# A gated cross-attention layer on one core: another order in the iteration, in the last batch and in the ramp, and 24 products of zeros ahead of the keys

## The chip, the core and the metric

The kernel runs on one core of a Trainium2 chip. The metric is the device time of one execution in microseconds (us). Five engines work side by side: PE (TensorE) multiplies, DVE (VectorE), ACT (ScalarE) and POOL (GpSimd) do elementwise work, and SP (SyncE) issues all DMAs. Each engine runs its own list of instructions strictly in the order in which it is written; engines wait for one another only on semaphores.

## What is computed

For 8 batches of 512 queries by 256 features, with 64 context keys each: a layer norm, 16-head cross attention (heads of 16 features) with a mask and one shared projection `Wq` for queries, keys and values, an output projection, a gated residual, a second layer norm, a feed-forward product in 8-bit floats, and a second gated residual.

```python
qh = _split_heads(q @ Wq.T + bq)            # q = layernorm(x); k = v = ctx
kh = _split_heads(k @ Wq.T + bq)
vh = _split_heads(v @ Wq.T + bq)
scores = einsum('bhqd,bhkd->bhqk', qh, kh) / sqrt(DK)
p_attn = softmax(where(mask == 0, -1e9, scores))
att = einsum('bhqk,bhkd->bhqd', p_attn, vh) @ Wo.T + bo
x = x + tanh(g_xattn) * att
y = fp8(layernorm(x) / s_in) @ fp8(kernel / s_k) * (s_in * s_k) + bias
x = x + tanh(g_ffn) * y
```

## The kernel before

All work is done batch by batch, and there is no scheduler: the order of the calls at the end of each engine's block is the order in which that engine works. It has three parts.

**The ramp** takes in the inputs (SP, lines 281 to 307), normalises batch 0 (`first_stats` on DVE, `first_deviation` on POOL, `first_norm` on ACT), projects the keys of all eight batches at once (`project_keys`, line 896), transposes the normalised batch (`z_transpose`, L909), projects the queries (`q_project`, L917), and makes the first scores.

**The loop** has seven iterations; iteration i works on several batches at once: c = i in attention, f = i + 1 in the maxima, g = i + 2 in the query projection, h = i + 3 in the first norm, r = i - 1 in the output projection, t = i - 2 in the feed-forward layer. PE makes the scores twice. `scores_by_query` (L942, L948) has the queries on partitions, so that `row_max` on DVE (L718) can find each query's largest score; `split_max` writes that maximum as two bfloat16 parts, `negmax_transpose` (L955) turns them, and `shift_copy` on ACT (L535) takes them out of PSUM. `scores_by_key` (L969 to L974) has the keys on partitions and subtracts the maximum; `exp` on ACT (L485) makes the probabilities, `weigh_values` (L986) multiplies them by the values beside a column of ones, so that the sums of the softmax come with it. `weighed_copy` (L511, L514) takes both out of PSUM. SP moves the sums to other partitions (`move_denominators`), DVE inverts them (`reciprocals`, L736), SP writes the reciprocals to memory and reads them back widened, and `attend` on POOL (L395) multiplies. Then come `out_project` (L1028), `residual` and `second_stats` on DVE (L751, L810), `second_deviation` on POOL, `second_norm` on ACT (L468), `u_transpose` (L1036), `u_quantise` (L529), `ffn` (L1048), `y_scale` (L540), `add_bias` and `output` on DVE.

PSUM has eight banks: two score buffers of two banks each, and `pv_ps`, `den_ps`, `front_ps` and `rear_ps`. The last of these serves the output projection, the transposes of the second norm and the feed-forward product of three different batches in turn, so `out_project(r, 0)` waits until `y_scale(t, 1)` has read it. Before iteration 0 DVE also prepares the scales and the 8-bit weights of the feed-forward layer (`prepare_scales`, L662 to L675; `prepare_ffn`, L679 to L693).

**The last batch** (c = 7) takes its softmax sums through PE instead of memory (`last_den_transpose`, `last_rden_transpose`) and runs its second half by halves of the queries.

## Time and profile before

| | |
|---|---|
| median of 3 runs | 226.33 us (225.02 to 227.1) |
| the profiled execution | 227.24 us, of which its span is 225.4 us |
| mean granted clock of PE in it | 0.931 of full |
| PE busy | 170.8 us (76%) |
| DVE busy | 128.5 us (57%) |
| ACT busy | 130.2 us (58%) |
| POOL busy | 90.0 us (40%) |
| DMA queue of SP | 18.07 MB, 28.5% of 16 engines' span |

Busy time is the sum of an engine's instructions; the span runs from the first event to the last. The loop begins at 36.15 us of the span, with the first `scores_by_key` of batch 0 on PE, and its seven iterations begin at 36.15, 54.53, 74.25, 94.20, 114.90, 136.00 and 156.58 us; the last batch begins at 176.07 us. A window of PE's granted clock reads 1.00 at 2.4 GHz and 0.50 at 1.2 GHz.

### The profile page before, as it was taken

What the parts mean: (1) busy time and instruction counts of PE and PEld (TensorE: products, weight loads), DVE (VectorE), ACT (ScalarE), POOL (GpSimd) and SP (SyncE); (2) the same over time, 40 slices, a digit from 0 to 9 for tenths busy, and PEclk for the clock granted to TensorE, in tenths of its full rate; (3) what the DMA queues carried; (4) which work ended last, traced back from release to release, by engine and by line L of the source; (5) the groups of instructions that cost most, each with busy time, mean ns of one, the idle gap of its engine ahead of it and who ended that gap; (6) DMA issues with size and microseconds to landing.
All of it is one profiled execution on the core that took longest, in us unless ns stands there. A gap on an engine that the chain in (4) does not pass through costs nothing. (4 is left out here: it accounts for less than half of the span.)

```text
span 225.4 us, 3529 instructions
## 1 busy us (share of the span) xinstructions
PE 170.8 (76%) x1156; PEld 85.5 (38%) x1156; DVE 128.5 (57%) x275; ACT 130.2 (58%) x225; POOL 90.0 (40%) x110
## 2 busy tenths in 40 slices
PE   0586555986978999997997999799968546784851
PEld 0242411342345345524642563365245211253630
DVE  2043789466278727965693697269456700147564
ACT  2332704676775599479937974973695335332352
POOL 0628133470537369067508633490344114004110
PEclk9999975899999999999999999999999958799785
DMA  6989700001241140135016211601340151002005
GB/s 202 264 219 356 177 0 0 4 3 28 59 116 26 28 145 4 34 100 158 13 39 163 85 29 29 186 6 29 91 124 14 34 149 51 0 0 94 0 0 186
DMA packets 17649, 18.28 MB, mean 81 GB/s; under 512 B 4192, under 2 KB 13664, under 8 KB 17632
## 3 DMA queue, kind: packets, MB, share of 16 engines
q1 hardware_dynamic: 17632, 18.07, 28.5%
q8 instruction: 9, 0.15, 0.3%
q14 instruction: 8, 0.07, 0.1%
HBM read 11.57 MB, written 4.42 MB: 71 GB/s over the span
## 5 line engine op out<-in xcount | busy, mean ns | idle before, releaser
L718 DVE TENSOR_REDUCE negmax<-score 128x16 f32<-128x1024 f32 x32 | 38.4, 1222 | 40.8 <-PE score L948 40.8
L485 ACT ACTIVATE probs<-score 128x1024 f32<-128x1024 f32 x32 | 31.0, 1015 | 21.1 <-PE score L974 21.1
L375 POOL TENSOR_SCALAR vare<-mv 128x4 f32<-128x4 f32 x15 | 3.8, 255 | 85.2 <-DVE mv L815 57.7
L917 PE MATMUL front_ps<-zT,wq 128*128 128x512 f32 x64 | 33.1, 641 | 1.6 <-DVE qf L713 0.9
L1028 PE MATMUL rear_ps<-wo,att 128*128 128x256 f32 x112 | 27.2, 386 | 4.8 <-POOL att L395 1.8
L395 POOL TENSOR_TENSOR att<-rden_wide,pv 128x512 f32<-128x512 f32 x14 | 17.5, 1273 | 20.6 <-DMA rden_wide<-rden_scratch 20.6
L1028 PEld LDWEIGHTS rear_ps<-wo,att 128*128 128x128 f32 x112 | 20.5, 190 | 12.4 <-issue 8.2
L460 ACT ACTIVATE z<-x_all,minus_mean,rstd 128x256 f32<-128x256 f32 x32 | 16.5, 594 | 12.2 <-POOL minus_mean L381 12.2
L468 ACT ACTIVATE u<-x_all,minus_mean,rstd 128x256 bf16<-128x256 f32 x28 | 14.5, 588 | 9.9 <-POOL minus_mean L381 9.8
L480 ACT ACTIVATE q_hi<-qf 128x512 fp32r<-128x512 f32 x16 | 10.0, 624 | 17.3 <-DVE qf L713 17.3
L971 PE MATMUL score<-qf,k_pairs 32*128 32x512 f32 x128 | 19.4, 676 | 0.0
L405 POOL TENSOR_TENSOR x_all<-x_all,bo_tg 128x1024 f32<-128x1024 f32 x8 | 19.1, 2384 | 0.0
L948 PE MATMUL score<-k_hi,q_hi 64*128 64x256 f32 x128 | 18.0, 370 | 0.0
L371 POOL TENSOR_SCALAR mbias<-mask_ti 128x512 bf16<-128x512 int32 x8 | 15.6, 1946 | 5.0 <-PE score L974 3.7
L917 PEld LDWEIGHTS front_ps<-zT,wq 128*128 128x128 f32 x64 | 11.3, 197 | 15.9 <-issue 15.0
L942 PE MATMUL score<-cb,mbias 64*128 64x512 bf16 x64 | 12.5, 385 | 6.0 <-ACT probs L485 5.6
L713 DVE TENSOR_SCALAR qf<-front_ps,bq 128x512 f32<-128x512 f32 x16 | 11.8, 739 | 8.6 <-PE front_ps L917 8.6
L377 POOL TENSOR_TENSOR rstd<-vare,minus_half 128x4 f32<-128x4 f32 x15 | 15.9, 1060 | 1.3
L986 PE MATMUL pv_ps<-probs,v_ones 64*32 64x512 f32 x112 | 15.2, 600 | 0.3 <-ACT weighed L514 0.3
L986 PE MATMUL den_ps<-probs,v_ones 64*32 64x512 f32 x112 | 15.2, 601 | 0.0
L756 DVE TENSOR_TENSOR yb<-y,bias_b 128x512 bf16<-128x512 bf16 x14 | 5.2, 397 | 17.2 <-ACT y L540 17.2
L751 DVE SCALAR_TENSOR_TENSOR x_all<-rear_ps,tgate,x_all 128x512 f32<-128x512 f32 x14 | 10.5, 749 | 7.6 <-PE rear_ps L1028 7.5
(103 smaller groups left out, 289.4 us busy)
## 6 DMA issues: line engine op xcount, KB each, us to landing
rden_wide<-rden_scratch SPq DMA_DIRECT2D x14, 256.0 KB
out_dram<-x_all SPq DMA_DIRECT2D x7, 512.0 KB, 5.9
x_all<-in_x_dram SPq DMA_DIRECT2D x1, 2560.0 KB, 15.4
mask_ti<-in_mask_t_dram SPq DMA_DIRECT2D x16, 128.0 KB, 5.3
pv<-weighed SPq DMA_DIRECT2D x56, 32.0 KB, 2.0
x_all<-in_x_dram SPq DMA_DIRECT2D x3, 512.0 KB, 7.0
ctxT<-in_ctx_t_dram SPq DMA_DIRECT2D x1, 512.0 KB, 6.3
out_dram<-x_all SPq DMA_DIRECT2D x2, 256.0 KB, 2.1
```

The costliest lines, as they stand in the source:

```text
L371: pool.tensor_scalar(mbias[p][:], mask_ti[p][:], 0.0, MASKED, ALU.is_equal, ALU.mult).then_inc(mt_ready, 1)
L377: pool.tensor_tensor(result[:], first[:], minus_half[:], ALU.pow).then_inc(result_done, 1)
L395: pool.tensor_tensor(att[:, m], rden_wide[:, m], pv[r % 2][:, m], ALU.mult).then_inc(att_ready, 1)
L405: pool.tensor_tensor(x_all[:, f], x_all[:, f], bo_tg[:].unsqueeze(1).broadcast_to((P, TILES, D)), ALU.add).then_inc(xres_ready, 1)
L460: ins = nc.scalar.activation(z[:, n], x_all[:, e, n], ACT.Identity, bias=minus_mean[:, n:n + 1], scale=rstd[:, n:n + 1])
L485: nc.scalar.activation(probs[:, 2 * g:2 * g + 2], score[g % 2][:, :].rearrange("p (a s) -> p a s", a=2), ACT.Exp, scale=float(DK) ** -0.5) ...
L718: nc.vector.tensor_reduce(negmax[:, n], score[n % 2][:, :].rearrange("p (h j) -> p h j", h=H), AX_X, ALU.max, negate=True).then_inc(max_do ...
L917: ins = mm(front_ps[:, :], wq[:, k, m * P:(m + 1) * P], zT[:, k], start=(k == 0), stop=(k == HALVES - 1))
L948: ins = mm(dst, q_hi[rows, m, q_cols], k_hi[p][rows, m].rearrange("p i j -> p (i j)"), start=False, stop=(m == 1))
L971: mm(dst[j], k_pairs[p][pairs[j], m].rearrange("p h j -> p (h j)"), qf[p][pairs[j], m], start=False, stop=False)
L986: ins = mm((pv_ps, den_ps)[q][32 * j:32 * j + 32, :], v_ones[c % 2][rows, pair], probs[rows, pair], start=True, stop=True)
L1028: ins = mm(dst, att[:, m, t * P:(t + 1) * P], wo[:, m], start=(m == 0), stop=(m == HALVES - 1))
```

## The change

- **Ramp.** Batch 0's input comes as two halves, the keys of batch 0 apart from the other seven batches' keys, the masks of batch 0 ahead of the bfloat16 constants (`cb`), and `wo` behind the input of batch 2. DVE normalises batch 0 (`first_z`) instead of ACT. PE first runs 24 products of a tile of zeros, whose result nobody reads, then projects the keys of batch 0 alone, and the rest of the keys between the first scores. The two query projections of batch 0 write two banks, and ACT takes the rounded queries straight from PSUM.
- **Iteration.** On PE, `u_transpose` stands ahead of the first `scores_by_query` and the second `weigh_values` ahead of the third; on ACT the copies of the weighed values move forward, and `first_norm(2)` moves from the ramp into iteration 0; on DVE `reciprocals` stands ahead of the residual, `residual(r, 1)` ahead of the outputs, and the scales and weights of the feed-forward layer are prepared in iteration 0; on POOL `second_deviation` stands ahead of `add_output_bias`. SP stores the reciprocals with two DMAs instead of four.
- **Last batch.** The two halves of the heads have PSUM banks, sums and reciprocals of their own, the bank assignments of the last two batches differ, and the order is new on PE, ACT and DVE.

The diff, cut to its core:

```diff
+        first_zt = front_ps, rear_ps
+        first_q = pv_ps, den_ps
+        first_keys = score[1][:, 0:2 * KEYS].rearrange("p (m j) -> p m j", m=2)
...
+        last_pv = pv_ps[:, :], score[0][:, 0:S]
+        last_den = den_ps[:, :], score[0][:, S:2 * S]
+        last_dent = front_ps[:, :], score[1][:, 0:S]
+        last_rden = den_ps[:, :], score[1][:, S:2 * S]
+        last_wo = score[0][:, 0:S], score[0][:, S:2 * S]
...
+        wo_dst = [(rear_ps[:, :], rear_ps[:, :])] * (B - 2) + [(front_ps[:, :], pv_ps[:, :])]
...
+            for h in range(2):
+                sp.dma_start(x_all[:, 0, 2 * h:2 * h + 2],
+                             x[0, 2 * h * P:2 * (h + 1) * P].rearrange("(t p) d -> p t d", p=P)).then_inc(x0_loaded[h], 16)
+            sp.dma_start(ctxT[:, :, 0:KEYS], keys_by_k[:, :, 0:KEYS]).then_inc(ctx0_loaded, 16)
             sp.dma_start(wq[:], wq_t.rearrange("(k p) n -> p k n", p=P)).then_inc(wq_loaded, 16)
-            sp.dma_start(ctxT[:], ctx_t.rearrange("(k p) n -> p k n", p=P)).then_inc(ctx_loaded, 16)
...
+            load_mask(0)
             sp.dma_start(cb[:], const_b16).then_inc(c_loaded, 16)
-            load_mask(0)
+            load_x(1, x_loaded[1])
+            sp.dma_start(ctxT[:, :, KEYS:], keys_by_k[:, :, KEYS:]).then_inc(ctx_loaded, 16)
...
-            sp.wait_ge(z_ready, 1)
             load_x(2, x_loaded[2])
+            sp.dma_start(wo[:], wo_t.rearrange("(k p) n -> p k n", p=P)).then_inc(w_loaded, 16)
...
+                for q in range(2):
+                    sp.dma_start(rden_dram[q:H:2].rearrange("j (c t) -> j c t", c=8), rden_rows[q:P:2]).then_inc(rden_stored, 16)
...
-                add_output_bias(i)
                 if has(t):
                     second_deviation(t)
+                add_output_bias(i)
...
+            def first_q_high(m):
+                act.wait_ge(q_done, m + 1)
+                act.wait_ge(c_loaded, 16 * C_LOADS)
+                nc.scalar.activation(q_hi[:, m], first_q[m][:, :], ACT.Identity, bias=bq[:, m:m + 1]).then_inc(qhi_ready, 1)
...
+            def rest_of_keys(m):
+                act.wait_ge(kt_done, m + 1)
+                for a in range(2):
...
-            first_norm(0)
             zt_copy(0, 0)
-            zt_copy(0, 1)
-            keys_twice()
-            q_high(0, 0)
-            gates()
-            q_high(0, 1)
-            first_norm(1)
+            first_q_high(0)
+            first_q_high(1)
             values_with_ones(0)
             key_pairs(0)
+            first_norm(1)
+            rest_of_keys(0)
             zt_copy(1, 0)
+            rest_of_keys(1)
             zt_copy(1, 1)
-            first_norm(2)
             shift_copy(0)
+            gates()
...
+                if i == 0:
+                    first_norm(2)
...
+                weighed_copy(c, 0, 0)
+                weighed_copy(c, 0, 1)
                 if has(t):
                     u_quantise(t)
-                weighed_copy(c, 0, 0)
-                weighed_copy(c, 0, 1)
                 if has(g):
                     zt_copy(g, 0)
+                weighed_copy(c, 1, 0)
+                weighed_copy(c, 1, 1)
                 if has(t):
                     y_scale(t, 0)
-                weighed_copy(c, 1, 0)
                 if has(g):
                     zt_copy(g, 1)
                 if has(t):
                     y_scale(t, 1)
-                weighed_copy(c, 1, 1)
...
-            last_pv_copy(0)
             exp(c, 3)
             u_quantise(t)
+            last_pv_copy(0)
+            last_spread_reciprocals(0)
             y_scale(t, 0)
+            last_pv_copy(1)
+            last_spread_reciprocals(1)
             y_scale(t, 1)
-            last_den_copy()
-            last_pv_copy(1)
-            last_spread_reciprocals(0)
-            last_spread_reciprocals(1)
             second_norm(r)
             u_quantise(r)
+            last_u_quantise(0)
             y_scale(r, 0)
+            last_u_quantise(1)
             y_scale(r, 1)
-            last_u_quantise(0)
-            last_u_quantise(1)
...
+                dve.wait_ge(rstd_done, 1)
+                for n in range(TILES):
+                    nc.vector.tensor_scalar(z[:, n], x_all[:, 0, n], mv[:, n, 0:1], rstd[:, n:n + 1], ALU.subtract,
+                                            ALU.mult).then_inc(z0_ready, 1)
...
+            nc.vector.memset(warm[:], 0.0).then_inc(warm_ready, 1)
             first_stats(0)
-            add_key_bias(0)
-            add_key_bias(1)
+            first_z()
+            first_key_bias()
+            first_zt_copy()
...
-            prepare_scales()
             q_float(1, 0)
-            prepare_ffn()
...
+                q_float(f, 1)
                 if has(h):
                     first_stats(h)
-                q_float(f, 1)
...
+                reciprocals(c)
+                if i == 0:
+                    prepare_scales()
+                    prepare_ffn()
...
-                reciprocals(c)
...
+                if has(r):
+                    residual(r, 1)
+                    second_stats(r, 1)
                 if has(t):
                     output(t, 0)
                     output(t, 1)
-                if has(r):
-                    residual(r, 1)
-                    second_stats(r, 1)
...
+            last_den_copy(0)
+            last_reciprocals(0)
+            last_den_copy(1)
+            last_reciprocals(1)
+            last_attend(0)
+            residual(r, 0)
+            last_attend(1)
+            second_stats(r, 0)
             add_bias(t, 0)
-            add_bias(t, 1)
-            residual(r, 0)
-            second_stats(r, 0)
-            last_reciprocals()
             residual(r, 1)
             second_stats(r, 1)
-            output(t, 0)
-            output(t, 1)
-            last_attend(0)
-            last_attend(1)
+            add_bias(t, 1)
             last_residual(0)
             last_norm_stats(0)
+            output(t, 0)
             last_residual(1)
             last_norm_stats(1)
+            output(t, 1)
+            last_second_norm(0)
+            last_second_norm(1)
             add_bias(r, 0)
-            last_second_norm(0)
+            output(r, 0)
             add_bias(r, 1)
-            last_second_norm(1)
-            output(r, 0)
             output(r, 1)
...
+            def project_first_keys():
+                pe.wait_ge(wq_loaded, 16)
+                pe.wait_ge(ctx0_loaded, 16)
...
+            def project_rest_of_keys(m):
+                pe.wait_ge(ctx_loaded, 16)
                 if m == 0:
-                    pe.wait_ge(wq_loaded, 16)
-                    pe.wait_ge(ctx_loaded, 16)
+                    pe.wait_ge(ztcopy_ready, 2)
+                else:
+                    pe.wait_ge(qf_ready, 2)
+                    pe.wait_ge(qhi_ready, 2)
...
+                if r == B - 2:
+                    if h == 0:
+                        pe.wait_ge(last_rden_ready, 1)
+                    else:
+                        pe.wait_ge(last_pv_copied, 1)
+                elif h == 0:
...
-            project_keys(0)
-            z_transpose(0, 0)
-            project_keys(1)
-            z_transpose(0, 1)
+            pe.wait_ge(warm_ready, 1)
+            for n in range(24):
+                mm(score[0][:, 0:S], warm[:, 0:P], warm[:], start=True, stop=True)
+            project_first_keys()
+            first_z_transpose()
             q_project(0, 0)
             q_project(0, 1)
             v_transpose(0)
             scores_by_query(0, 0)
             scores_by_query(0, 1)
+            project_rest_of_keys(0)
+            scores_by_query(0, 2)
+            project_rest_of_keys(1)
+            scores_by_query(0, 3)
             z_transpose(1, 0)
-            scores_by_query(0, 2)
             z_transpose(1, 1)
-            scores_by_query(0, 3)
...
-                scores_by_query(f, 0)
                 if has(t):
                     u_transpose(t)
+                scores_by_query(f, 0)
                 if has(g):
                     z_transpose(g, 0)
                 scores_by_query(f, 1)
+                weigh_values(c, 1)
                 scores_by_query(f, 2)
                 if has(t):
                     ffn(t, 0)
-                weigh_values(c, 1)
                 if has(g):
                     z_transpose(g, 1)
+                scores_by_query(f, 3)
                 if has(t):
                     ffn(t, 1)
-                scores_by_query(f, 3)
...
+            scores_by_key(B - 1, 1)
+            last_weigh_values(0)
+            last_weigh_values(1)
+            last_weigh_values(2)
             u_transpose(t)
-            last_weigh_values(0)
-            scores_by_key(B - 1, 1)
-            last_weigh_values(1)
+            last_weigh_values(3)
+            last_den_transpose(0)
             ffn(t, 0)
+            last_den_transpose(1)
+            last_rden_transpose(0)
             ffn(t, 1)
-            last_weigh_values(2)
-            last_weigh_values(3)
             out_project(r, 0)
-            last_den_transpose()
+            last_rden_transpose(1)
             out_project(r, 1)
-            last_rden_transpose(0)
-            last_rden_transpose(1)
...
+            last_ffn_project(0)
             last_u_transpose(1)
-            last_ffn_project(0)
```

How the lists stand now, at three places. The first is DVE around iteration 0, where the weights of the feed-forward layer (`wf...`) are made. Before, with the last of them, then `q_float(1, 1)`, the maxima of batch 1, `reciprocals(0)` and `q_float(2, 0)` (`qf`):

```order
L693 TENSOR_TENSOR wf_q<-wf,pv 128x512
L701 BN_STATS stats<-x_all 128x6 x4
L706 BN_AGGR mv<-stats 128x2 x4
L713 TENSOR_SCALAR qf<-front_ps,bq 128x512
L718 TENSOR_REDUCE negmax<-score 128x16 x4
L726 CAST negmax_b<-negmax 128x16x16
L729 TENSOR_TENSOR negmax_b<-negmax,negmax_b 128x16x16
L736 RECIPROCAL rden_rows<-den_rows 128x64
L713 TENSOR_SCALAR qf<-front_ps,bq 128x512
L701 BN_STATS stats<-x_all 128x6 x4
L706 BN_AGGR mv<-stats 128x2 x4
```

Of the change, from the last of the scales to the queries of batch 2 (its `x2` is `q_float(2, 0)` and `q_float(2, 1)`):

```order
L717 TENSOR_SCALAR sc<-sc 128x1
L721 TENSOR_SCALAR wf_f<-wf,sc 128x512
L723 TENSOR_SCALAR wf_c<-wf_f 128x512
L724 TENSOR_SCALAR wf_8h<-wf_f 128x512
L726 CAST wf<-wf_c 128x512
L727 TENSOR_SCALAR wf_f<-wf_8h 128x512
L729 TENSOR_SCALAR wf_c<-wf_8h 128x512
L731 SCALAR_TENSOR_TENSOR wf_e<-wf_c,wf_f 128x512
L735 TENSOR_TENSOR wf_q<-wf,wf_e 128x512
L757 TENSOR_SCALAR qf<-front_ps,bq 128x512 x2
L745 BN_STATS stats<-x_all 128x6 x4
L750 BN_AGGR mv<-stats 128x2 x4
```

The weights stood ahead of `q_float(1, 1)`; now they stand between `reciprocals(0)`, whose row is eight above the first shown, and `q_float(2, 0)`.

The second is ACT in an iteration, from the second pair of `exp` (`probs`) to the last use of the copies; `v_ones` is `values_with_ones`, `u` is `u_quantise`, `pv` and `weighed` are the `weighed_copy` of each half, `zT` is `zt_copy`, `y` is `y_scale`. Before:

```order
L485 ACTIVATE probs<-score 128x1024 x2
L565 ACTIVATE v_ones<-front_ps 64x8x16 x2
L529 ACTIVATE u<-rear_ps,sc 128x1024
L511 ACTIVATE pv<-pv_ps 128x512
L514 ACTIVATE weighed<-den_ps 128x512
L475 ACTIVATE zT<-front_ps 128x512
L540 ACTIVATE y<-rear_ps,sc 128x512
L511 ACTIVATE pv<-pv_ps 128x512
L475 ACTIVATE zT<-front_ps 128x512
L540 ACTIVATE y<-rear_ps,sc 128x512
L514 ACTIVATE weighed<-den_ps 128x512
```

And of the change:

```order
L518 ACTIVATE probs<-score 128x1024 x2
L598 ACTIVATE v_ones<-front_ps 64x8x16 x2
L548 ACTIVATE pv<-pv_ps 128x512
L551 ACTIVATE weighed<-den_ps 128x512
L562 ACTIVATE u<-rear_ps,sc 128x1024
L503 ACTIVATE zT<-front_ps 128x512
L548 ACTIVATE pv<-pv_ps 128x512
L551 ACTIVATE weighed<-den_ps 128x512
L573 ACTIVATE y<-rear_ps,sc 128x512
L503 ACTIVATE zT<-front_ps 128x512
L573 ACTIVATE y<-rear_ps,sc 128x512
```

The first pair of copies moved ahead of `u_quantise`; of the second pair the `weighed` one moved from behind the last `y_scale` to ahead of the first.

The third is PE in the last batch, after the first `scores_by_key`. Before, from `u_transpose` of batch 5 (`rear_ps<-cb,u`) over the first weighing (`last_v_blk` the values, `cf` the ones of the sums), the second `scores_by_key` and the second weighing to the feed-forward product of batch 5:

```order
L1036 MATMUL rear_ps<-cb,u 128x128 x8
L1001 MATMUL pv_ps<-probs,last_v_blk 32x512 x2
L1007 MATMUL den_ps<-probs,cf 32x512 x2
L969 MATMUL score0<-mbias1,cb 128x512 x2
L969 MATMUL score1<-mbias1,cb 128x512 x2
L971 MATMUL score0<-qf1,k_pairs1 128x512 x2
L971 MATMUL score1<-qf1,k_pairs1 128x512 x2
L974 MATMUL score0<-shift1,cb 128x512 x2
L974 MATMUL score1<-shift1,cb 128x512 x2
L1001 MATMUL pv_ps<-probs,last_v_blk 32x512 x2
L1007 MATMUL den_ps<-probs,cf 32x512 x2
L1048 MATMUL rear_ps<-wf_q,u8 128x256 x8
```

And of the change, from the end of the second `scores_by_key`:

```order
L1049 MATMUL score0<-shift1,cb 128x512 x2
L1049 MATMUL score1<-shift1,cb 128x512 x2
L1076 MATMUL pv_ps<-probs,last_v_blk 32x512 x2
L1080 MATMUL den_ps<-probs,cf 32x512 x2
L1076 MATMUL pv_ps<-probs,last_v_blk 32x512 x2
L1080 MATMUL den_ps<-probs,cf 32x512 x2
L1076 MATMUL score0<-probs,last_v_blk 32x512 x2
L1080 MATMUL score0<-probs,cf 32x512 x2
L1114 MATMUL rear_ps<-cb,u 128x128 x8
L1076 MATMUL score0<-probs,last_v_blk 32x512 x2
L1080 MATMUL score0<-probs,cf 32x512 x2
L1087 MATMUL front_ps<-cf,den0 128x128 x4
```

The second `scores_by_key` no longer stands behind `u_transpose`, and the third and fourth weighing write into the score buffer.

## Rows read from the trace of the kernel before

**Rows 1.** Timeline of the ramp: start us, us, engine, line, operation [idle before <-releaser]

```profile
8.22 3.75 PE L896 MATMUL score<-ctxT,wq 128*128 128x512 f32 x4 [8.22 <-DMA ctxT<-in_ctx_t_dram]
...
8.32 2.07 ACT L460 ACTIVATE z<-x_all,minus_mean,rstd 128x256 f32<-128x256 f32 x4 [6.33 <-POOL minus_mean L381]
...
16.06 1.98 PE L917 MATMUL front_ps<-zT,wq 128*128 128x512 f32 x4 [0.69 <-ACT zT L475]
...
22.45 0.39 PE L942 MATMUL score<-cb,mbias 64*128 64x512 bf16 x2 [0.16 <-ACT q_hi L480]
...
27.58 1.22 DVE L718 TENSOR_REDUCE negmax<-score 128x16 f32<-128x1024 f32 x1 [0.18 <-PE score L948]
...
33.45 2.07 ACT L460 ACTIVATE z<-x_all,minus_mean,rstd 128x256 f32<-128x256 f32 x4 [5.83 <-POOL minus_mean L381]
...
36.15 1.04 PE L969 MATMUL score<-mbias,cb 64*128 64x512 bf16 x4 [3.21 <-ACT shift L535]
```
**Rows 2.** Busy time by stretch: PE, PEld, DVE, ACT, POOL, granted clock, DMA share, GB/s

```profile
36.00:41.00 5.00, 4.85 (x18) 1.64 (x19) 4.79 (x14) 1.87 (x4) 0.00 (x0) 0.52 0.01 2
```
**Rows 3.** Timeline, the scales, the feed-forward weights and iteration 0 to 1

```profile
31.24 0.13 DVE L662 RECIPROCAL sc<-scale_in 128x2 f32<-128x2 f32 x1
...
32.23 0.20 DVE L675 TENSOR_SCALAR sc<-sc 128x1 f32<-128x1 f32 x1
...
33.38 2.35 POOL L405 TENSOR_TENSOR x_all<-x_all,bo_tg 128x1024 f32<-128x1024 f32 x1
...
33.65 2.37 DVE L679 TENSOR_SCALAR att<-wf,sc 128x512 f32<-128x512 bf16 x1
...
36.05 0.43 DVE L681 TENSOR_SCALAR att<-att 128x512 f32<-128x512 f32 x1
...
38.84 0.69 DVE L693 TENSOR_TENSOR wf_q<-wf,pv 128x512 bf16<-128x512 fp8e4 x1
...
54.53 0.61 PE L969 MATMUL score<-mbias,cb 64*128 64x512 bf16 x4
...
56.45 1.94 ACT L485 ACTIVATE probs<-score 128x1024 f32<-128x1024 f32 x2 [0.40 <-PE score L974]
```
**Rows 4.** Timeline of PE, places in iterations 1 to 6

```profile
68.60 1.99 PE L1028 MATMUL rear_ps<-wo,att 128*128 128x256 f32 x8 [1.83 <-POOL att L395]
...
74.25 0.60 PE L969 MATMUL score<-mbias,cb 64*128 64x512 bf16 x4
...
88.44 1.97 PE L1028 MATMUL rear_ps<-wo,att 128*128 128x256 f32 x8 [0.36 <-ACT y L540]
...
123.58 0.39 PE L942 MATMUL score<-cb,mbias 64*128 64x512 bf16 x2 [1.40 <-ACT probs L485]
...
136.00 0.60 PE L969 MATMUL score<-mbias,cb 64*128 64x512 bf16 x4
...
140.00 0.61 PE L969 MATMUL score<-mbias,cb 64*128 64x512 bf16 x4 [0.20 <-ACT probs L485]
...
156.58 0.60 PE L969 MATMUL score<-mbias,cb 64*128 64x512 bf16 x4
```
**Rows 5.** Timeline of the last batch

```profile
176.07 0.60 PE L969 MATMUL score<-mbias,cb 64*128 64x512 bf16 x4
...
183.39 1.03 PE L1036 MATMUL rear_ps<-cb,u 128*128 128x128 bf16 x8 [5.43 <-ACT u L468]
...
186.22 1.04 PE L969 MATMUL score<-mbias,cb 64*128 64x512 bf16 x4
...
207.49 2.07 ACT L468 ACTIVATE u<-x_all,minus_mean,rstd 128x256 bf16<-128x256 f32 x4 [4.08 <-POOL minus_mean L381]
...
212.45 0.61 PE L1036 MATMUL rear_ps<-cb,u 128*128 128x128 bf16 x8
...
222.08 0.75 DVE L804 SCALAR_TENSOR_TENSOR x_all<-last_yb,tgate,x_all 128x512 f32<-128x512 bf16 x1
```
**Rows 6.** DMA issues of the first 40 us: KB each, us from issue to landing

```profile
cb<-in_const_b_dram SPq DMA_DIRECT2D x1, 128.0 KB, 5.6
```

220 lines of the change are left out of this document (123 added, 97 removed).

## The prediction

> **What bounds the kernel now.** I read the timeline in three stretches, because no engine is busy for more than 76% of the span, so that what counts is which wait ends last at each place.
>
> *Ramp, 0 to 36.15.* PE starts at 8.22, when the last keys land, and its first four records of 512 columns take 3.75 us, those at 16.06 take 1.98: it starts at half rate. The first scores of batch 0 stand at 22.45, the last of their four maxima ends at 28.80 (27.58 + 1.22), and then the kernel stands nearly still until 36.15: ACT's `shift_copy`, which releases PE there, is behind `first_norm(2)`, which waited 5.83 us for its statistics and ran from 33.45 for 2.07 [rows 1]. PE idles, and its granted clock falls to 0.52 (1.2 GHz for nearly all of it) between 36 and 41 [rows 2].
>
> *Loop, 36.15 to 176.07.* Seven iterations of 18.38, 19.72, then four from 74.25 to 156.58, 20.58 each in the mean, and one of 19.49 [rows 3 to 5]. PE is nearly full, but for waits: 1.40 for ACT's third `exp` at 123.58, 0.36 before `out_project(r, 0)` for `y_scale` at 88.44, 0.20 at 140.00 for the first `exp` pair [rows 4].
>
> *Last batch, 176.07 to 222.83* (222.08 + 0.75), 46.8 us, with 2.6 more for the last store up to 225.4. PE idles 5.43 before `u_transpose` of batch 5, which waits for a norm; the second `scores_by_key` of the last batch is behind it and starts at 186.22, 10.15 after the first, where the loop needs 4.0 (140.00 - 136.00) [rows 4, 5].
>
> **The change part by part.** I write T0 to T7 for the starts of the seven iterations and of the last batch.
>
> *Ramp.* The transposes of batch 0 now wait for the constants (cb), not for all keys. cb landed 5.6 after its issue [rows 6], issued sixth; now it is ninth, behind the half input, the few keys and the masks, some 0.5 to 0.6 each: issued near 4.9, landed between 9.2 and 10.5; I take 9.8. The norm of batch 0 is no later: ACT began it at 8.32 [rows 1], and DVE needs fewer of POOL's steps. From 9.8: eight transposes (estimate 1.2), copies on ACT and DVE side by side (0.9 with the hop), two projections without a copy between (1.98 each, overlapping by 0.2: 3.7), rounding on ACT (0.75): scores at 16.35 instead of 22.45. Then four maxima of 1.22, with 0.7 for `q_float(0, 1)` ahead of them and 0.9 lost to the rest of the keys on PE between the scores: 22.85 against 28.80. `split_max`, the turn and `q_project(1, 0)` (1.98) end at 26.2, and `shift_copy` is no longer behind `first_norm(2)`. **T0 26.2, a gain of 9.95**, of which some 4 are the moved norm and the half clock.
>
> The 24 products of zeros: no row shows one. Below, at 0.2 us (half the 0.39 of two bfloat16 records at 22.45), they take 4.7; above, at the 0.94 of a cold record at 8.22, 22.5 [rows 1]. They are single bfloat16 records, like those at 22.45, so I take some ten at 0.4 and the rest at 0.2, from 1.1 to 8.5. That lies under the wait for cb, so it costs nothing; at the upper bound it would cost 14. If they don't lift the clock, two projections run at 3.75 instead of 1.98: 3.5 more.
>
> *Iteration 0.* It took 18.38. In 36 to 41 PE did 4.85 us of work at 0.52 [rows 2], about 2.3 more than at full rate. Without that, and with `first_norm(2)` (2.07) now between its exps, which were waited for only in part (0.5): 16.8.
>
> *Iteration 1.* It took 19.72, 1.83 of them a wait of PE for `attend` at 68.60 [rows 4], which should end, as the reciprocals now go out earlier: 17.9. But `prepare_scales` and `prepare_ffn` move in front of `q_float(2, 0)`. Eight small operations from 31.24 to 32.43; then eight from 33.65 to 39.53, the first of 2.37 us beside POOL's 33.38 to 35.73, the second, of the same size, 0.43 [rows 3]. POOL has nothing to do in the new place, so I take 0.45: 1.2 + 4.0 = 5.2. `reciprocals(0)` follows `split_max` and ends, behind it, the turn and `q_project(2, 0)` on PE being still to come, some 1.6 before T1 (estimate), so the weights end at T1 + 3.6, `q_float(2, 0)` at T1 + 4.4. Behind it on ACT stand `q_high(2, 0)` and then `exp(1, 0)`, and for those PE's second `scores_by_key`. exp began at T1 + 1.92 (56.45) [rows 3] and now begins at T1 + 5.2: 3.3 later. Its cover in the ramp (ACT's wait for batch 2) is gone. 17.9 + 3.3 = **21.2**. The two iterations: 38.0 against 38.1.
>
> By the Trainium skill, page "SBUF — State Buffer", section "SBUF: two separate sides", DVE in its fast mode and POOL lock each other out for a whole instruction; the 2.37 beside 0.43 [rows 3] agrees. If `add_output_bias` met the weights again, its rule would make the sum 1.9 more.
>
> *Iterations 2 to 5.* DVE's `residual(r, 1)` no longer waits behind 1.4 us of outputs, so the second norm is ready as the exps end, and the 1.40 at 123.58 goes. But `out_project(r, 0)` waits for the second `y_scale`, and on ACT one more copy (0.6) now stands ahead of it. In iteration 2, which had no such stall, `out_project` began at T2 + 14.19 (88.44 - 74.25) [rows 4]; now at 14.8. 19.95 + 0.6 = 20.6, against a mean of 20.58: **no change**. Iteration 6 keeps the stall's gain, as it has no front copies: 18.7, a gain of 0.8.
>
> *Last batch.* `scores_by_key` of both halves at once: the second at T7 + 4.0, 6.1 earlier than 10.15. The four weighings follow the exps; `residual(6, 1)` and its statistics end near T7 + 20.6, after `out_project(6, ...)` at 13.9 to 18.4 (two of 1.97 with a transpose between). `second_norm(6)` starts at T7 + 22.7, against 31.42 (207.49 - 176.07) [rows 5]. From its end (209.56) to the end of the last DVE record were 13.27, of which 2.9 was a wait of `u_transpose`, at 212.45, for PE's output projection [rows 5]; that wait is gone, but `add_bias`, `y_scale` and halves interleave, and PE has little to do before it, so that I take 12.4: 22.7 + 2.1 + 12.4 = **37.2 against 46.8, a gain of 9.6**.
>
> *Sum.* 9.95 + 0.1 + 0 + 0.8 + 9.6 = 20.4: a span of 205.0 instead of 225.4. The profiled execution took 227.24, 0.9 above the median of the runs; I subtract from the median: 226.3 - 20.4 = **206**.
>
> **The rivals.**
>
> *A, the sum holds* (203 to 210): 0.55.
>
> *B, the loop gains as well.* If the copy ahead of `y_scale` is hidden behind PE's own work, each of iterations 2 to 5 loses its stall: up to 1.4 each, 5.6 in all: 200. For it speaks that PE is fuller; against it the 0.36 of rows 5, which shows that `y_scale` is waited for already. 0.15.
>
> *C, the clock falls in new waits.* PE idles some 3.3 us in iteration 1, and in the last batch around the second norm. One fall costs 2.3 [rows 2]; three of them 7: 213. 0.15. By the Trainium skill, page "TensorE: Matmul & The Clock Gate", section "HAM oscillation — how this bites in real kernels", bursts of products parted by waits fall back to half rate each time; the trace agrees in the ramp, where 0.52 follows PE's wait [rows 2].
>
> *D, the last batch is bound by DVE.* Its list there is one queue, where a copy, two reciprocals, two products and two residuals stand in a fixed order, and one late item holds all. If half of the 9.6 is lost: 211. 0.10.
>
> *E, slower.* The second `weigh_values` now stands ahead of the third `scores_by_query` and waits for a copy by ACT; DVE's maxima, the turn and the next iteration's scores follow. If that copy came 3 us late in all seven iterations, 21 us would go and the gain with them: 227 or more. It decides from 2.9 per iteration. Against it: the copy moved forward on ACT too, ahead of `u_quantise`. 0.03.
>
> *F, no change within 1%* (about what a measurement of this kernel can tell from no change): ramp and last batch would both have to keep their length though their named waits go, or the products of zeros take their upper bound and C comes on top. 0.02.
>
> **How the numbers follow.** The predicted time is that of A, 206. A, most of B, C and D lie in 199 to 213, which leaves out the rest of B (199 and below), of C, E and F, under 2 in 10. Faster by over 1%: A to D, 0.95; within 1%: 0.02; slower: 0.03.
>
> **What would show it.** In the profile after: the first `scores_by_key` near 26 and the first scores near 16; the zeros ending before cb lands; a wait of 3 us of ACT for DVE in iteration 1, behind eight operations on the weights; iterations 2 to 5 of 20 to 21 us with PE's wait at the first `scores_by_query` gone and one at `out_project(r, 0)` of about 1; the last batch of 37 us with the second `scores_by_key` 4 us after the first. The prediction is wrong if cb or the zeros hold the transposes beyond 11, if the loop's period leaves 19.5 to 21.5, or if the last batch takes over 41.

## The result, and the profile after

The changed kernel takes 210.1 us (median of 4 runs, 208.8 to 211.6) against 226.7 us of the kernel before in the same comparison (median of 4 runs, 225.0 to 231.1): a ratio of 0.929, 95% interval 0.920 to 0.939. The prediction was 206, with a range of 199 to 213. The profiled execution took 210.6 us, of which its span is 208.8 us. In experiment 6 below three of four executions were over 1.5% longer than the fourth, so that kernel is compared by stretches at the full clock, not by its time.

The page of the kernel after, the row of the granted clock in 40 slices of 5.2 us:

```profile
PEclk9999999995899999999999999999999999999555
```

PE is busy for 170.9 us, against 170.8 before, in a shorter span; 7.68 of them are the zeros. The clock has two low places: the slice from 47 to 52 us, and the last three.

I use one table for all kernels. It has the start of each iteration, which is the first `scores_by_key` of it in the timeline of PE, turned into lengths; "last" is from the start of the last batch to the end of the span.

| | T0 | i0 | i1 | i2 | i3 | i4 | i5 | i6 | last |
|---|---|---|---|---|---|---|---|---|---|
| before | 36.15 | 18.38 | 19.72 | 19.95 | 20.70 | 21.10 | 20.58 | 19.49 | 49.3 |
| predicted | 26.2 | 16.8 | 21.2 | 20.6 | 20.6 | 20.6 | 20.6 | 18.7 | 39.8 |
| after | 26.19 | 16.97 | 23.80 | 20.35 | 21.10 | 21.10 | 21.10 | 20.06 | 38.1 |

**Ramp.** Timeline of the kernel after (start us, us, engine, line, operation, how often, and in brackets the idle time before it and what ended it), answering to [rows 1]:

```profile
1.18 7.68 PE L1169 MATMUL score<-warm 128*128 128x512 bf16 x24 [1.18 <-DVE warm L865]
...
9.53 0.28 PE L969 MATMUL front_ps<-cf,z 128*128 128x128 f32 x1
...
11.36 1.98 PE L989 MATMUL pv_ps<-zT,wq 128*128 128x512 f32 x4 [0.79 <-DVE zT L699]
...
15.84 0.39 PE L1015 MATMUL score<-cb,mbias 64*128 64x512 bf16 x2 [0.56 <-ACT q_hi L508]
...
26.19 0.61 PE L1044 MATMUL score<-mbias,cb 64*128 64x512 bf16 x4
```

The zeros end at 8.86, the keys' products (8.69 to 9.69) and the transposes follow without a wait, and the projection takes 1.98 instead of the 3.75 of the first products before, the keys'. The first scores stand at 15.84, batch 0 enters the loop at 26.19.

**Iteration 1**, answering to [rows 3], DVE, ACT and PE of the kernel after:

```profile
47.20 0.75 DVE L757 TENSOR_SCALAR qf<-front_ps,bq 128x512 f32<-128x512 f32 x1
...
47.98 0.63 ACT L513 ACTIVATE q_hi<-qf 128x512 fp32r<-128x512 f32 x1 [5.31 <-DVE qf L757]
48.09 3.75 PE L989 MATMUL front_ps<-zT,wq 128*128 128x512 f32 x4 [3.05 <-DVE qf L757]
48.52 1.92 ACT L518 ACTIVATE probs<-score 128x1024 f32<-128x1024 f32 x2
```

Busy time of PE, PEld, DVE, ACT and POOL, granted clock, DMA share and GB/s from 46 to 52 us of the same kernel:

```profile
46.00:52.00 6.00, 3.91 (x6) 1.31 (x8) 2.03 (x4) 2.46 (x3) 0.00 (x0) 0.57 0.52 132
```

The weights end at 47.28, `q_float(2, 0)` runs in the same moment, and ACT and PE had waited 5.31 and 3.05 us for it. `exp` starts 5.36 after T1 (43.16). Then PE works at half rate (0.57): its projection takes 3.75.

**Iterations 3 to 5.** One of them, by DVE, POOL, ACT and PE, answering to [rows 4]:

```profile
89.15 1.38 DVE L809 SCALAR_TENSOR_TENSOR x_all<-yb,tgate,x_all 128x512 f32<-128x512 bf16 x2
...
89.32 0.63 POOL L399 TENSOR_SCALAR vare<-mv 128x4 f32<-128x4 f32 x1 [8.38 <-DVE mv L862]
90.04 1.39 POOL L401 TENSOR_TENSOR rstd<-vare,minus_half 128x4 f32<-128x4 f32 x1
...
92.07 2.09 ACT L496 ACTIVATE u<-x_all,minus_mean,rstd 128x256 bf16<-128x256 f32 x4 [0.90 <-POOL minus_mean L405]
...
94.43 0.61 PE L1114 MATMUL rear_ps<-cb,u 128*128 128x128 bf16 x8
95.73 0.39 PE L1015 MATMUL score<-cb,mbias 64*128 64x512 bf16 x2 [0.69 <-ACT probs L518]
...
101.95 0.69 ACT L573 ACTIVATE y<-rear_ps,sc 128x512 bf16<-128x512 f32 x1 [0.36 <-PE rear_ps L1128]
...
102.79 1.97 PE L1106 MATMUL rear_ps<-wo,att 128*128 128x256 f32 x8 [0.87 <-ACT y L573]
```

PE's wait of 1.40 for the third `exp` has become 0.68 to 0.69, with `u_transpose` (94.43) now ahead of it. There is a wait of 0.87 before `out_project(r, 0)`, near the 0.96 predicted, and ahead of it ACT's second `y_scale` (101.95) waits 0.36 for PE's `ffn(t, 1)`, which now stands behind the last `scores_by_query`. What the prediction did not have is the norm's wait of 0.90: the two outputs of DVE now run beside POOL's second deviation, whose addition takes 0.63 and whose power 1.39. In iteration 2, which has no outputs yet, the same two take 0.23 and 1.04.

**Last batch**, answering to [rows 5]:

```profile
174.67 0.61 PE L1044 MATMUL score<-mbias,cb 64*128 64x512 bf16 x4 [2.11 <-ACT probs L518]
...
192.47 2.08 ACT L496 ACTIVATE u<-x_all,minus_mean,rstd 128x256 bf16<-128x256 f32 x4 [7.48 <-POOL minus_mean L405]
...
194.61 1.04 PE L1114 MATMUL front_ps<-cb,u 128*128 128x128 bf16 x8 [3.04 <-ACT u L496]
...
205.57 0.75 DVE L851 SCALAR_TENSOR_TENSOR x_all<-last_yb,tgate,x_all 128x512 f32<-128x512 bf16 x1
```

The second `scores_by_key` follows the first by 4.0 us (10.15 before), `second_norm(6)` stands at T7 + 21.8 (31.42 before), and DVE ends at 206.32.

### The profile page after: what moved, and what is told of

Same layout as the page of the kernel before. It is cut to its first block and busy times, and to the rows that moved or that the text cites. A ratio compares the mean times of both kernels' runs of the same rounds, so it can differ in the third digit from the quotient of the medians.

```text
span 208.8 us, 3610 instructions
## 1 busy us (share of the span) xinstructions
PE 170.9 (82%) x1192; PEld 88.4 (42%) x1192; DVE 128.8 (62%) x283; ACT 127.8 (61%) x222; POOL 94.0 (45%) x110
## 5 line engine op out<-in xcount | busy, mean ns | idle before, releaser
L399 POOL TENSOR_SCALAR vare<-mv 128x4 f32<-128x4 f32 x15 | 5.5, 368 | 87.0 <-DVE mv L862 65.4
L989 PE MATMUL front_ps<-zT,wq 128*128 128x512 f32 x56 | 29.3, 647 | 3.3 <-DVE qf L757 3.0
L1106 PE MATMUL rear_ps<-wo,att 128*128 128x256 f32 x96 | 23.2, 385 | 5.1 <-ACT y L573 4.4
L1106 PEld LDWEIGHTS rear_ps<-wo,att 128*128 128x128 f32 x96 | 17.7, 190 | 11.0 <-issue 8.9
L496 ACT ACTIVATE u<-x_all,minus_mean,rstd 128x256 bf16<-128x256 f32 x28 | 14.6, 592 | 12.1 <-POOL minus_mean L405 12.0
L513 ACT ACTIVATE q_hi<-qf 128x512 fp32r<-128x512 f32 x14 | 8.7, 625 | 18.2 <-DVE qf L757 18.2
L1021 PE MATMUL score<-k_hi,q_hi 64*128 64x256 f32 x128 | 18.7, 371 | 0.0
L1046 PE MATMUL score<-qf,k_pairs 32*128 32x512 f32 x128 | 18.7, 654 | 0.0
L757 DVE TENSOR_SCALAR qf<-front_ps,bq 128x512 f32<-128x512 f32 x14 | 10.5, 749 | 12.6 <-PE front_ps L989 12.6
L401 POOL TENSOR_TENSOR rstd<-vare,minus_half 128x4 f32<-128x4 f32 x15 | 17.3, 1154 | 1.3
L503 ACT ACTIVATE zT<-front_ps 128x512 f32<-128x512 f32 x15 | 9.0, 602 | 10.5 <-PE front_ps L969 8.5
L488 ACT ACTIVATE z<-x_all,minus_mean,rstd 128x256 f32<-128x256 f32 x28 | 14.5, 592 | 0.0
L798 DVE SCALAR_TENSOR_TENSOR x_all<-rear_ps,tgate,x_all 128x512 f32<-128x512 f32 x12 | 8.9, 742 | 8.5 <-PE rear_ps L1106 8.5
```

The lines of the kernel that those rows point to most:

```text
L401: pool.tensor_tensor(result[:], first[:], minus_half[:], ALU.pow).then_inc(result_done, 1)
L496: ins = nc.scalar.activation(u[:, n], x_all[:, t, n], ACT.Identity, bias=minus_mean2[:, n:n + 1], scale=rstd2[:, n:n + 1])
L989: ins = mm(dst[:, :], wq[:, k, m * P:(m + 1) * P], zT[:, k], start=(k == 0), stop=(k == HALVES - 1))
L1021: ins = mm(dst, q_hi[rows, m, q_cols], k_hi[p][rows, m].rearrange("p i j -> p (i j)"), start=False, stop=(m == 1))
L1046: mm(dst[j], k_pairs[p][pairs[j], m].rearrange("p h j -> p (h j)"), qf[p][pairs[j], m], start=False, stop=False)
L1106: ins = mm(dst, att[:, m, t * P:(t + 1) * P], wo[:, m], start=(m == 0), stop=(m == HALVES - 1))
```

## The experiments

All start from the changed kernel; the times are medians, the ratios against the kernel before.

**1. Without the zeros.**

```diff
-            pe.wait_ge(warm_ready, 1)
-            for n in range(24):
-                mm(score[0][:, 0:S], warm[:, 0:P], warm[:], start=True, stop=True)
```

> The changed kernel (210.1 us) without the 24 products of zeros; nothing else. In its profile the zeros ran from 1.18 to 8.86 and the products of the first keys followed at 8.69, the transposes at 9.53. Theory (the zeros raise PE's clock and hold the keys some 2 us): without them the keys start near 6.4, the transposes near 8.3 (z is done at 8.16), but PE is at half rate: the two query projections take 3.75 each instead of 1.98 and 1.88, first scores near 18.5 instead of 15.84, first scores_by_key near 29.5 instead of 26.19: 213 to 214 us. Rival (the keys and transposes would lift the clock by themselves, the zeros are in the way): transposes 1.2 earlier, all else as it was, first scores_by_key near 25.0: 209 us.

211.9 us, ratio 0.937 (0.928 to 0.946). Timeline of PE without the zeros:

```profile
8.51 0.47 PE L969 MATMUL front_ps<-cf,z 128*128 128x128 f32 x1 [0.66 <-DMA cb<-in_const_b_dram]
...
11.26 3.78 PE L989 MATMUL pv_ps<-zT,wq 128*128 128x512 f32 x4 [0.78 <-DVE zT L699]
...
18.79 0.39 PE L1015 MATMUL score<-cb,mbias 64*128 64x512 bf16 x2 [0.56 <-ACT q_hi L508]
...
44.20 3.21 PE L989 MATMUL front_ps<-zT,wq 128*128 128x512 f32 x4
```

The transposes begin 1.02 earlier, at half rate; the projections take 3.78 and 3.17, the first scores come at 18.79 instead of 15.84, and T0 is 29.12: 2.9 later. So the zeros are worth 2.9 at T0, though they hold up the transposes by a microsecond (2.4 to 3.7 against all the kernels below with 24 zeros, whose T0 lies between 25.46 and 26.68). The difference at the end is smaller. Behind a wait of 2.11 the projection at 44.20 ran at half rate (3.21), so that iteration 0 took 18.22, where the changed kernel has the same wait of 2.11 and kept its clock; DVE's work on the weights went on meanwhile, `exp` came at T1 + 3.99, and iteration 1 took 20.40.

**2. The weights in one gap.** `prepare_scales` ahead of iteration 0's first maximum, `prepare_ffn` ahead of iteration 1's.

```diff
                 if has(h):
                     first_stats(h)
+                if i == 0:
+                    prepare_scales()
+                if i == 1:
+                    prepare_ffn()
                 row_max(f, 0)
...
                 reciprocals(c)
-                if i == 0:
-                    prepare_scales()
-                    prepare_ffn()
```

> The changed kernel with the work on the feed-forward weights taken out of the place behind the reciprocals of iteration 0: prepare_scales goes into VectorE's wait ahead of the first maximum in iteration 0, prepare_ffn into the same wait in iteration 1 (VectorE waited 1.74 and 2.18 us there). In the changed kernel the first exp pair of iteration 1 began at T1 + 5.36 and the iteration took 23.80. Theory (those 5.06 us of work stand ahead of q_float(2, 0), q_high and exp behind it, and the fall of PE's clock behind the wait costs some 2 more): exp at about T1 + 2, iteration 1 of 18.5, though the maxima of iteration 1 come some 1.8 later: 18.5 to 20 us; in all 205 to 207 us, granted clock 0.9 or more from 43 to 52. Rival 1 (PE's clock falls there for another reason): only 3.3 less, 206.8 us, clock still near 0.5 in one slice. Rival 2 (the wait is passed on to PE's next wait for VectorE's maxima): under 1 us, 209 to 210 us.

206.4 us, ratio 0.910 (0.901 to 0.919). ACT, POOL and PE in iteration 1, which begins at 43.64:

```profile
45.56 1.94 ACT L518 ACTIVATE probs<-score 128x1024 f32<-128x1024 f32 x2 [0.40 <-PE score L1050]
...
50.51 1.46 POOL L401 TENSOR_TENSOR rstd<-vare,minus_half 128x4 f32<-128x4 f32 x1
...
55.12 0.39 PE L1016 MATMUL score<-cb,mbias 64*128 64x512 bf16 x2 [0.84 <-DVE negmax L762]
...
55.73 2.49 POOL L422 TENSOR_TENSOR att<-rden_wide,pv 128x512 f32<-128x512 f32 x2
...
58.27 1.99 PE L1107 MATMUL rear_ps<-wo,att 128*128 128x256 f32 x8 [1.39 <-POOL att L422]
```

`exp` starts at T1 + 1.92, as in the kernel before, and the clock stays up. But the iteration takes 20.28, more than the theory's 18.5 to 20, and the rows give two reasons: PE waits 0.84 for a maximum, which stands behind the weights on DVE, and 1.39 for `attend`, the wait that the prediction had called ended. Part of the second is made by the weights too. Beside them POOL's deviation and mask bias, which stand ahead of `attend`, take 5.3 us (the power 1.46); in experiment 9, away from the weights, they take 3.7 (1.04), and `attend` starts 10.5 after T1 instead of 12.1.

**3. The weights in three pieces.** `prepare_ffn(0)` holds its first three operations, the next piece three, the last two.

```diff
+                if i == 0:
+                    prepare_scales()
+                    prepare_ffn(0)
                 q_float(f, 1)
                 if has(h):
                     first_stats(h)
+                if i < 2:
+                    prepare_ffn(i + 1)
                 row_max(f, 0)
...
```

> The changed kernel with prepare_scales and prepare_ffn cut into three pieces, each in a wait of VectorE that is long enough for it: the scales and the first three weight products ahead of q_float(1, 1) in iteration 0 (it waited 2.99 us there), three more ahead of iteration 0's first maximum (1.74), the last two ahead of iteration 1's (1.89 to 2.18). With the whole of prepare_ffn ahead of iteration 1's first maximum that iteration took 20.28, and PE waited 0.84 for a maximum and 1.39 for attend there. Theory (the stall and these two waits are all the work on the weights costs): iteration 0 stays at 17.0, iteration 1 takes 18.2 to 18.6, in all 2 us less than with the whole piece in one gap: 204.5 us. Rival (iteration 1 is no shorter than the 20.3 of the iterations behind it, whatever VectorE does): 206.4 us, iteration 1 of 20.2.

211.0 us, ratio 0.926 (0.919 to 0.934): a miss. POOL and DVE in iteration 0, PE in iteration 1, and the window from 34 to 39:

```profile
28.55 2.54 POOL L432 TENSOR_TENSOR x_all<-x_all,bo_tg 128x1024 f32<-128x1024 f32 x1
...
28.91 2.46 DVE L723 TENSOR_SCALAR wf_c<-wf_f 128x512 f32<-128x512 f32 x1
...
31.63 0.74 DVE L763 TENSOR_SCALAR qf<-front_ps,bq 128x512 f32<-128x512 f32 x1
...
60.41 1.99 PE L1114 MATMUL rear_ps<-wo,att 128*128 128x256 f32 x8 [1.44 <-POOL att L422]
```

```profile
34.00:39.00 5.00, 4.19 (x36) 1.89 (x36) 3.53 (x7) 2.86 (x6) 4.41 (x6) 0.69 0.02 3
```

In the new place the second operation on the weights met POOL's `add_output_bias` and took 2.46 instead of 0.43. `q_float(1, 1)` came 5.8 after T0 instead of 3.84, the clock fell (0.69), and iteration 0 took 20.8. Iteration 1, free of all but 1.4 us of the weights, took 19.43, with PE's wait of 1.44 for `attend` still there; POOL's deviation ahead of it ran beside those 1.4 us and took 0.8 longer than in experiment 9. Both theories were off: it is shorter than 20.3, but not 18.4.

**4. The outputs in the next iteration's gap.**

```diff
                 if has(h):
                     first_stats(h)
+                if has(t - 1):
+                    output(t - 1, 0)
+                    output(t - 1, 1)
                 row_max(f, 0)
...
                     second_stats(r, 1)
-                if has(t):
-                    output(t, 0)
-                    output(t, 1)
...
+            output(t - 1, 0)
+            output(t - 1, 1)
             last_den_copy(0)
```

> The changed kernel with the two output products of VectorE moved from the end of an iteration to the wait ahead of the first maximum of the next one. In the changed kernel they run beside GpSimd's second_deviation, whose small addition takes 0.63 instead of 0.23 and whose power 1.39 instead of 1.04, and the second norm then waits 0.90. Theory (this delay of 0.75 passes on through exp, the copies and y_scale to PE): the power takes 1.04 again, the norm's wait of 0.90 is gone, iterations 3 to 5 take 20.35 as iteration 2 does instead of 21.1, iteration 6 some 0.7 less: 207 us. Rival (PE's own work and the wait of 0.87 for y_scale set the period, the norm's delay is hidden): 210 us, iterations 3 to 5 still 21.0 or more.

206.0 us, ratio 0.910 (0.900 to 0.920). PE in iteration 1, and POOL, ACT and PE in iteration 3, which begins at 84.97:

```profile
47.80 1.96 PE L991 MATMUL front_ps<-zT,wq 128*128 128x512 f32 x4 [3.23 <-DVE qf L757]
...
87.30 1.04 POOL L401 TENSOR_TENSOR rstd<-vare,minus_half 128x4 f32<-128x4 f32 x1
...
88.98 2.08 ACT L496 ACTIVATE u<-x_all,minus_mean,rstd 128x256 bf16<-128x256 f32 x4 [0.16 <-POOL minus_mean L405]
...
99.69 1.97 PE L1108 MATMUL rear_ps<-wo,att 128*128 128x256 f32 x8 [0.87 <-ACT y L573]
```

The power takes 1.04, the norm's wait is 0.16, iterations 2 to 5 take 20.33 to 20.34 and iteration 6 takes 19.31. The norm's delay passes on to PE in full, 0.75 an iteration, four times. The rest of the difference between the profiled spans (203.3 and 208.8) is T0 and iteration 1, where the clock stayed at 1.00 behind a wait of 3.23 (21.95 instead of 23.80).

**5. The outputs back ahead of the residual,** the place they had before the change.

```diff
+                if has(t):
+                    output(t, 0)
+                    output(t, 1)
                 if has(r):
                     residual(r, 1)
                     second_stats(r, 1)
-                if has(t):
-                    output(t, 0)
-                    output(t, 1)
```

> The changed kernel with only one part of the loop's new order undone: VectorE's two output products stand ahead of residual(r, 1) again, as before the change. Theory (what counts is when the second norm is ready; the outputs cost the residual 1.4 us there, against 0.75 of slower GpSimd work behind it): power 1.04 again, but the second norm begins 0.6 to 0.7 us later than in the changed kernel, 0.6 in each of iterations 3 to 6 and in the last batch less: 212 to 213 us. Rival (the move of the outputs behind the residual is worth the whole stall of 1.4 per iteration): 215 us or more. Rival (period set elsewhere): 210 us.

210.7 us, ratio 0.928 (0.920 to 0.937). ACT and PE in iteration 3, which begins at 85.03:

```profile
89.68 2.07 ACT L496 ACTIVATE u<-x_all,minus_mean,rstd 128x256 bf16<-128x256 f32 x4 [0.79 <-POOL minus_mean L405]
...
93.32 0.39 PE L1015 MATMUL score<-cb,mbias 64*128 64x512 bf16 x2 [0.56 <-ACT probs L518]
```

POOL's power takes 1.04, the norm waits 0.79 for a later residual, and iterations 3 to 5 take 20.97, against 21.10. So this part of the change moved a delay from DVE to POOL, without gain or loss; the 0.6 that I expected was 0.13 to the other side. PE's wait for the third `exp` is 0.56 here, so that it did not shrink from 1.40 by this part.

**6. The whole iteration of before,** with the new ramp, zeros and last batch: the copies on ACT, the order of PE, the reciprocals and outputs on DVE and `add_output_bias` on POOL as they were. `first_norm(2)`, the weights, `first_stats(h)` and SP's two stores stay where the change puts them.

```diff
...
                 scores_by_query(f, 1)
-                weigh_values(c, 1)
                 scores_by_query(f, 2)
                 if has(t):
                     ffn(t, 0)
+                weigh_values(c, 1)
...
```

> The changed kernel (new ramp, zeros, new last batch) with the order of the iteration of before on TensorE, ScalarE, VectorE and GpSimd, but for first_norm(2), the weights behind the reciprocals of iteration 0 and first_stats(h) behind q_float(f, 1), which stay. In the kernel before iterations 2 to 6 took 19.95, 20.70, 21.10, 20.58 and 19.49, together 101.8; in the changed kernel 20.35, three times 21.10 and 20.06, together 103.7. Theory (the new order in itself brings nothing and loses about what the outputs behind the residual cost): iterations 2 to 6 together 101 to 103, 208 to 210 us. Rival 1 (the new order is a gain that shows only with the new ramp and last batch): 213 us or more, PE's waits of 1.4 back in each iteration. Rival 2 (it is a loss by more): 206 us or less.

Its executions took 209.1 to 212.3 us. Its iteration 1 took 25.95 in the profiled execution, at a fallen clock; its iterations 2 to 6 ran at the full clock. The window over them, and where they begin and end on PE:

```profile
69.00:171.00 102.00, 91.18 (x697) 47.29 (x694) 67.77 (x135) 73.95 (x129) 49.60 (x55) 1.00 0.26 71
```

```profile
68.88 0.61 PE L1044 MATMUL score<-mbias,cb 64*128 64x512 bf16 x4
...
171.35 0.61 PE L1044 MATMUL score<-mbias,cb 64*128 64x512 bf16 x4
```

They take 20.79, 20.79, 20.81, 20.58 and 19.50, 102.5 in all, against 103.7 with the new order. The new order saves 0.44 in iteration 2 and loses 0.3 to 0.6 in the others. That is the forecast of no change, within 1.2 us of five iterations. PE's wait for the third `exp` is 1.05 to 1.41 in iterations 3 to 6 here, with `u_transpose` behind it again.

**7. The last batch's second scores behind `u_transpose`,** as before.

```diff
             scores_by_key(B - 1, 0)
+            u_transpose(t)
             scores_by_key(B - 1, 1)
             last_weigh_values(0)
             last_weigh_values(1)
             last_weigh_values(2)
-            u_transpose(t)
```

> The changed kernel with u_transpose of batch 5 ahead of the second scores_by_key of the last batch again, as before the change; nothing else. The norm that u_transpose waits for ends at T7 + 6.8 (177.5 - 170.67) in the changed kernel, not at T7 + 9.4 or later as before, so the second scores start near T7 + 7.5 instead of T7 + 4.0. Theory of the prediction (the scores of the last batch's second half are on the path to the end): 3.5 us of delay, all of which shows at the end: 213.5 us, second_norm(6) at T7 + 25 instead of 21.8. Rival (the last batch is bound by VectorE's list and by the second norm, and has slack ahead of its second half): under 1 us, 210 to 211 us, second_norm(6) at T7 + 22.

213.9 us, ratio 0.935 (0.927 to 0.944). PE and ACT of the last batch, which begins at 167.75, and the window around the wait:

```profile
174.64 1.04 PE L1114 MATMUL rear_ps<-cb,u 128*128 128x128 bf16 x8 [5.00 <-ACT u L496]
175.61 1.03 PE L1044 MATMUL score<-mbias,cb 64*128 64x512 bf16 x4
...
193.84 2.07 ACT L496 ACTIVATE u<-x_all,minus_mean,rstd 128x256 bf16<-128x256 f32 x4 [7.48 <-POOL minus_mean L405]
```

```profile
172.00:180.00 8.00, 5.36 (x36) 2.00 (x40) 0.00 (x0) 3.15 (x6) 5.15 (x5) 0.59 0.28 88
```

The second scores start at T7 + 7.86 (theory 7.5), PE waits 5.00 and then runs at 0.59, and `second_norm(6)` starts at T7 + 26.1, 4.3 later than in the changed kernel. So these scores are on the path to the end, and all of the delay shows: 3.9 of later start, and 0.4 that goes with the half rate.

**8. Zeros before the last feed-forward products.**

```diff
             last_out_project(1)
+            for n in range(13):
+                mm(score[1][:, 0:S], warm[:, 0:P], warm[:], start=True, stop=True)
             u_transpose(r)
```

> The changed kernel with 13 more products of zeros on PE between the last output projection, which ends at 191.57, and u_transpose of batch 6, which waits till 194.6 for the second norm. In the changed kernel the clock granted there is half, u_transpose takes 1.04, the feed-forward products 1.01 to 1.06. Theory (one fall of the clock lies on the path to the end): these products take 0.6 each as in the loop, granted clock 0.9 or more from 193 to 200, end 1.0 to 2.0 us earlier: 208.5 us. Rival (ScalarE and VectorE set the last stretch, PE has slack there): products faster, end the same within 0.4. Second rival (13 products don't hold the clock up over the waits that follow them): the later products at 1.03 again, 0.5 less.

207.0 us, ratio 0.909 (0.902 to 0.916). ACT and PE at the end, and the window there:

```profile
191.04 2.08 ACT L496 ACTIVATE u<-x_all,minus_mean,rstd 128x256 bf16<-128x256 f32 x4 [7.48 <-POOL minus_mean L405]
193.17 0.62 PE L1114 MATMUL front_ps<-cb,u 128*128 128x128 bf16 x8 [0.23 <-ACT u L496]
```

```profile
188.00:203.00 15.00, 8.26 (x55) 5.19 (x54) 11.66 (x29) 6.88 (x11) 4.44 (x8) 0.99 0.21 73
```

The clock is 0.99 there, `u_transpose` takes 0.62. From the start of `second_norm(6)` to the end of the span it is 14.3 us (205.3 - 191.04), in the changed kernel 16.3 (208.8 - 192.47): one fall of the clock costs 2.1 on this path. The other differences between the two are iteration 1 (21.67 here), T0 (25.64), and a low clock in the last batch's first wait here, by which the norm stands at T7 + 23.1 instead of 21.8.

**9 and 10. Four things put right, and `attend` early.** The first has the outputs of experiment 4; the scales ahead of iteration 0's first maximum, the first six operations on the weights ahead of `q_float(2, 1)` in iteration 1, the last two in iteration 2; 17 zeros in the ramp, 13 as in experiment 8 and 8 between the last batch's scores. The second also has:

```diff
                 if has(t):
                     second_deviation(t)
+                if has(r):
+                    attend(r, 0)
+                    attend(r, 1)
                 add_output_bias(i)
...
```

> The changed kernel with four things put right together: VectorE's outputs in the wait ahead of the next iteration's first maximum; the scales ahead of iteration 0's first maximum, six of the weight products ahead of q_float(2, 1) in iteration 1, where GpSimd has nothing to do, and the last two ahead of iteration 2's first maximum; 17 products of zeros in the ramp instead of 24; 13 more ahead of u_transpose(6) and 8 between the last batch's two scores_by_key. Theory (each of the readings so far holds, and they add up): first scores_by_key near 25.2, iteration 0 17.0, iteration 1 19.4 with PE's wait of 1.4 for attend in it, iterations 2 to 5 20.33, iteration 6 19.3, last batch 36: span 198.3, 200 us. Rival 1 (GpSimd meets the weight products in the new place again, as it did when a piece of 0.43 took 2.46): iteration 1 of 21 or more, 202 us or more. Rival 2 (17 products don't hold the clock): first scores_by_key near 28, 203 us.

> The same kernel as the one with four things put right, and GpSimd's attend of the batch before stands ahead of add_output_bias and of the next first_deviation and mask bias in every iteration instead of behind them. Theory (PE's wait for attend in iteration 1, 1.39 to 1.44 in the runs so far and 1.83 in the kernel before, is GpSimd's queue, in which attend stands behind a deviation that waits for VectorE's statistics, and not the reciprocals): the wait is gone, iteration 1 takes 18.0 instead of 19.4, iterations 2 to 5 as they were, 1.4 less in all. Rival (the reciprocals' way through memory sets when attend can start): wait of about 1.4 stays, no difference. Second rival (first_norm is late behind the attends): iterations 2 to 5 longer by up to 1 each.

200.4 us, ratio 0.885 (0.880 to 0.890), and 200.1 us, ratio 0.882 (0.878 to 0.887): both beat both kernels, and they can't be told apart. The first has T0 24.59, iterations of 16.95, 18.69, four of 20.33 to 20.34 and 19.29, and 36.7 for the rest. Iteration 1 of the first on POOL and PE, of the second on POOL and PE, and of the kernel before on POOL:

```profile
52.01 2.51 POOL L422 TENSOR_TENSOR att<-rden_wide,pv 128x512 f32<-128x512 f32 x2
...
54.58 1.99 PE L1118 MATMUL rear_ps<-wo,att 128*128 128x256 f32 x8 [0.70 <-POOL att L422]
```

```profile
50.62 2.52 POOL L422 TENSOR_TENSOR att<-rden_wide,pv 128x512 f32<-128x512 f32 x2 [14.32 <-DMA rden_wide<-rden_scratch]
...
60.86 0.61 PE L1055 MATMUL score<-mbias,cb 64*128 64x512 bf16 x4 [0.78 <-ACT k_pairs L539]
```

```profile
66.05 2.50 POOL L395 TENSOR_TENSOR att<-rden_wide,pv 128x512 f32<-128x512 f32 x2 [3.49 <-DMA rden_wide<-rden_scratch]
```

With the weights out of the way, PE's wait for `attend` is 0.70. Moved forward, it goes, but 0.78 for `k_pairs` comes in its place, since the deviation of batch 4 now starts at 55.53 instead of 47.95 and its norm on ACT is late. And `attend` itself could not start before 50.62, 8.9 after T1: it then waits for the reciprocals' way through memory. Both readings were half right: the queue costs 1.6 of its start (10.5 after T1 without the move), memory sets the rest. In the kernel before, memory alone set it: POOL stood idle 3.49 for the reciprocals, up to 11.5 after T1.

**11. The second `y_scale` sooner,** on top of experiment 9: on ACT `u_quantise` ahead of the first copies of weighed values, `y_scale(t, 0)` ahead of the second ones, `y_scale(t, 1)` ahead of `zt_copy(g, 1)`, and on PE:

```diff
                 scores_by_query(f, 1)
+                if has(t):
+                    ffn(t, 0)
                 weigh_values(c, 1)
                 scores_by_query(f, 2)
                 if has(t):
-                    ffn(t, 0)
+                    ffn(t, 1)
                 if has(g):
                     z_transpose(g, 1)
                 scores_by_query(f, 3)
-                if has(t):
-                    ffn(t, 1)
```

> The kernel with four things put right (200.4 us, iterations 2 to 5 of 20.33), and the path to the second y_scale shortened: ScalarE's u_quantise ahead of the first two copies of weighed values, its second y_scale ahead of the second zt_copy; on PE ffn(t, 0) ahead of the second weigh_values and ffn(t, 1) ahead of z_transpose(g, 1). Theory (what sets an iteration's period now is ScalarE's list from the first exp to the second y_scale, for which PE waits 0.87 before out_project(r, 0)): y_scale ends some 0.8 earlier, the wait goes, period 19.5 to 19.8, 3 to 4 us less in all. Rival (the maxima of the fourth scores_by_query, now 0.9 later behind weigh_values and ffn, and the turn behind them take the place of that wait): the wait of 0.87 for y_scale is replaced by one for VectorE at negmax_transpose, period 20.2 to 20.6, no difference.

200.2 us, ratio 0.878 (0.871 to 0.884), against 200.4: no difference. PE in iteration 4, which begins at 81.98:

```profile
96.22 1.99 PE L1118 MATMUL rear_ps<-wo,att 128*128 128x256 f32 x8
...
98.40 0.40 PE L1040 MATMUL score<-cb,negmax_b 128*128 128x128 bf16 x4 [0.19 <-DVE negmax_b L779]
```

The wait of 0.87 for `y_scale` is gone, PE now waits for `negmax_b`, as the rival had it, and the period is 20.25 instead of 20.33. Two paths of about equal length end there, one over `ffn(t, 1)` and `y_scale`, one over DVE's maxima. Iteration 0, whose order is the same as in experiment 9, took 18.48 in this profile at a fallen clock.

## Why the prediction was right, and where it was wrong

The sign and the range held, and in the main the mechanism of the ramp and of the last batch; in the loop several steps did not. The span came out 3.8 longer than the 205.0 of the sum.

- **Ramp: right in size, wrong in what holds the transposes.** 26.2 against 26.19, first scores 16.35 against 15.84. The zeros went nearly as forecast: until 5.85 their weight loads stand 0.43 apart, then 0.21, in all 7.68, up to 8.86 instead of 8.5 (ten at 0.4 and 14 at 0.2 would have ended at 7.9). But they don't lie under the wait for `cb`, and "costs nothing" was wrong. `cb` landed 3.1 after its issue at 4.97, not 5.6 [rows 6], and it was the zeros that held the keys and transposes to 9.53. That this lies near the 9.8 put down for `cb` is luck. In the eight kernels with 24 zeros the transposes begin between 8.82 and 10.04, the later the more of the products run at the slow rate, and T0 follows some 16.65 behind, at 25.46 to 26.68. With 17 zeros they begin at 7.87 to 8.09, and T0 is 24.57 to 24.78. So the last seven cost 0.7 to 2.1. That the zeros lift the clock is shown by experiment 1: without them 2.9, where the sum had 3.5. The other parts of the ramp (inputs in a new order, the norm on DVE, `first_norm(2)` moved) were not taken apart, so that their share of the gain is read from rows only.
- **Iteration 0: right** (16.8 against 16.97).
- **Iteration 1: the size of the wait right, its base too small.** `exp` was forecast at T1 + 5.2 and came at 5.36. The base of 17.9 rested on PE's wait for `attend` [rows 4] going away because the reciprocals go out earlier. They do come earlier, at T1 + 8.9 (experiment 10) instead of 11.5. But `attend` stands on POOL behind a deviation, which waits for DVE's statistics, and a mask bias, and so starts at T1 + 10.5; PE still waits 0.70 for it, and the iteration without the stall takes 18.69 (experiment 9). The waits of 1.39 and 1.44 in experiments 2 and 3 are longer because the weights slow that deviation there. The stall of 3.3 covered about half of the wait (0.35 is left in experiments 4 and 5): where the clock held, in experiments 4, 5, 7 and 8, the iteration took 21.67 to 21.95, near the 21.2 of the sum. In the profiled execution of the changed kernel a fall of the clock came on top, 1.9 to 2.1 (23.80 against those). That is rival C, at the place it named and near the 2.3 it priced.
- **Iterations 2 to 5: "no change" right for the whole (20.91 in the mean, 20.58 before), wrong in its parts.** PE's wait for `y_scale` is 0.87, where the forecast was 0.6 more than the 0.36 of [rows 4]. But the copy is not what ends last: ACT's list comes to `y_scale` and waits 0.36 more for `ffn(t, 1)`, which the change puts behind the last `scores_by_query`. The sum had no term for that, and the size came out by luck. The 1.40 was to go because the residual no longer waits behind the outputs and the norm is ready as the exps end. That step failed: with the outputs ahead of the residual again the wait is 0.56, with them behind it 0.68 (experiment 5), and the norm waits 0.79 and 0.90. What shrank the wait is `u_transpose`, whose 0.61 of products now stand ahead of it; with them behind it again it is 1.05 to 1.41 (experiment 6). Behind the first scores a wait of 0.73 for `values_with_ones` (0.17 before) takes that back. The outputs now lie beside POOL's second deviation, and that gave 0.75 back as a later norm: without outputs in either place the norm waits 0.16 (experiment 4). The step left out what runs on POOL in the outputs' new place. The Trainium skill, page "SBUF — State Buffer", section "SBUF: two separate sides", says that a DVE operation with two SBUF inputs also takes the port pair that DVE and POOL share, for a whole instruction. The outputs have two such inputs, and the rows agree: 0.23 became 0.63, 1.04 became 1.39. I had cited that section for the weights alone, where experiment 3 bears it out too (2.46 instead of 0.43).
- **Iteration 6: wrong**, 20.06 for 18.7. I had it keep the stall's gain because it has no front copies. It has the same late norm and the same 0.87 for `y_scale`; with the outputs moved it took 19.31, as little as before (19.49).
- **Last batch: right, and undersized.** 11.2 gained (49.3 to 38.1) instead of 9.6. `second_norm(6)` came at 21.8 for 22.7, and from its end to DVE's last record it was 11.77 for 12.4. Experiment 7 shows that the earlier second scores are worth 4.3 of this; what the banks, sums and reciprocals of their own and the new order on DVE and ACT brought was not taken apart. Rival D, half of the gain lost in DVE's list, did not come: DVE waits 4.61, 2.52 and 3.60 us there. Between 185.98 and 197.0, though, it works almost without a pause, so that it may still bind that stretch. Rival C has a second place here: of the 38.1, 2.1 are a fall of the clock (experiment 8). The Trainium skill, page "TensorE: Matmul & The Clock Gate", section "HAM oscillation — how this bites in real kernels", says that products in bursts between waits fall back to half rate. The granted clock of 0.57 after PE's wait in iteration 1, and the 0.99 with zeros in the wait at the end, agree; the 1.00 behind the same wait in iteration 1 of experiments 4, 5, 7 and 8 does not.
- **The sum.** Against 205.0: +0.2 in iteration 0, +2.6 in iteration 1, -0.25 in iteration 2, +1.5 in iterations 3 to 5, +1.35 in iteration 6, -1.65 at the end: 208.8. Case A is what happened, with the fall of case C in iteration 1, and with a loop from iteration 2 on that is 2.6 longer, for which the last batch made up in part.

**What stays open.** Behind PE's wait in iteration 1 the clock fell in the profiles of the changed kernel and of experiment 6 (waits of 3.05 and 3.32), and stayed at 1.00 in those of experiments 4, 5, 7 and 8 (3.23, 2.96, 2.93 and 2.95). The four executions of the changed kernel took 207.0, 207.8, 208.8 and 209.8 us of span, at granted clocks of 0.955, 0.956, 0.947 and 0.948, so that it may differ between executions of one kernel too. Nothing here settles what decides it. Nor was it tried to send the reciprocals past memory.

## What to carry to other kernels

When work is moved out of a stall, look up what every other engine does in its new place: here 1.4 us of outputs left one wait and made another through POOL, and an operation of 0.43 took 2.46. A stall that goes uncovers the wait that it covered, so the base of such a term should be read from a place without either. A wait of the size that was forecast can have another cause than the forecast one, so look at what ended it. Where PE stands idle on the path, products that nobody reads can pay for themselves: 24 at the start were worth some 3 us at T0, 13 near the end 2.1, but each one beyond what the wait holds costs its own time.

## What the runs showed of the hardware

- In the first microseconds the records give a granted clock of 1.00 while products run at half rate: from 1 to 6 us of the kernel after, the zeros' weight loads stand 0.43 apart, then 0.21. What a product takes is the better witness there. How long the slow rate lasts differs between executions: the same 24 zeros took 6.98 to 8.19 us.
- A DVE `scalar_tensor_tensor` on two SBUF tiles (1.38 for two) stretched POOL operations on four elements a partition from 0.23 to 0.63 and from 1.04 to 1.39, and the other way round DVE's own steps beside POOL went from 0.43 to 2.46.
